# Graph attention's setup: V's token sum from column sums, V's low part through TensorE and ScalarE, V's products among the maxima

## The chip, the cores and the metric

The kernel runs on the 8 cores of one Trainium2 chip, as one program with different data layouts. The time is that of the slowest core, in microseconds (us). In all stages but the last two each core works on all 4096 tokens by itself, and nothing in the stage described here is exchanged between cores.

TensorE (PE in the profile) multiplies into PSUM; its weight loads are listed apart as PEld. VectorE (DVE), ScalarE (ACT) and GpSimd (POOL) do the rest, and SyncE (SP) issues the large transfers. The profile gives TensorE's granted clock as a share of full speed: 1.00 is 2.4 GHz and 0.50 is 1.2 GHz.

## The reference

Four blocks follow each other, each on a layer norm of x (4096 tokens, 128 features), each added to x. The third is graph attention with 2 heads of 64:

```python
q = (x @ Wq).reshape(N, HEADS, DH)
k = (x @ Wk).reshape(N, HEADS, DH)
v = (x @ Wv).reshape(N, HEADS, DV)
scores = jnp.einsum('hnd,mhd->hnm', q * SCALE, k)
...
attn = jax.nn.softmax(jnp.where(adj > 0, scores, NEG_INF), axis=-1)
sat = jnp.einsum('hnm,mhd->nhd', attn, v).reshape(N, V_DIM)
out = jnp.concatenate([sat[:SIZE_U] @ weightr, sat[SIZE_U:] @ weightd], axis=0)
out = leaky_relu(out + bias, 0.01)
```

The other blocks (a graph attention with rank-one scores, a mixture of experts, a causal self attention with a feed forward part) are the same in both kernels.

## The kernel before

`stage_layernorm` normalises x into Y (VectorE), turns it into YT with features on partitions (TensorE transposes, 4 token tiles to a chunk of 512 tokens, `NC` = 8 chunks), and ScalarE copies each chunk out of PSUM (L149). Then the block of `stage_graph_attention` starts. Its orders on all engines come from one list of due times, `schedule()`: each piece has a number, the list is sorted by it, and every engine takes the pieces of its kind in that order.

**Items.** The setup is 41 items. The first 32 ("units") are the q and k projections of a head and a chunk: one float32 product of 512 columns (L1393) into one of four PSUM banks in turn (`banks[n % PP]`: two of `pt`, then `poA`, `poB`). ScalarE copies the high half-precision part (one copy for q, L1347; two half-height ones for k, L1349 and L1350), and VectorE subtracts it to get the low part (`low_item`, L1302 and L1305). Item n waits until the low part of item n - 4 has left its bank. Items 32 to 39 are V of each chunk, token tiles on partitions (4 products with weights of YT, L1397), with a high part by ScalarE (L1354) and a low part by VectorE (L1310). Both parts lie in the tile `V`.

**The last item.** Attention treats masked and unmasked terms with a sum of V over all tokens. Item 40 makes it with 128 products of one column, one for each token tile, head and part of V (L1406), which wait for all of V. VectorE copies the sum out (`sumV`, L1316), four small products multiply it by the two output weights (L1413), and VectorE copies that into a row of `We` (L1318). The first scores wait behind it in TensorE's queue.

**Maxima.** For the first chunk of 512 queries the largest score of each row is needed ahead of the scores. A maximum is one pair of products (L1424, L1425) of 1024 keys into a slot of `pm`, and one reduction by VectorE (L1243). The 16 maxima of head 0 stand among the items; head 1's come among the first scores. After the 16th, VectorE makes the row of maxima (L1248 to L1254, L1260) and TensorE turns it (L1434).

**Scores.** A unit of scores is a key tile of a head: products L1461, L1463, and L1466 (the mask) into a bank of `pt`, an exponential by ScalarE (L1365) to float32 `ga_probs`, its low part by GpSimd (L1232), and the products with V (L1478, and L1491 to L1494 later). There are 64 units to a chunk, 512 in all. Between units ScalarE converts the next chunk's mask (L720). Its first conversion and the load of the exponential's table stand in its queue between the last V copy and the first exponential.

Of the kernel before, what the change touches and what calls it, by code (L numbers as in the profile page):

```python
# [13 lines left out]
ALU = mybir.AluOpType  # L14
# [7 lines left out]
P = 128  # L22
# [3 lines left out]
CT = 4  # L26
# [75 lines left out]
class Norm:  # L102
# [40 lines left out]
    def scalar(self, act, behind=None):  # L143
# [3 lines left out]
        for c in range(NC):  # L147
            act.wait_ge(self.turned, self.flip + c + 1)
            self.k.nc.scalar.activation(self.YT[:, c * CW:(c + 1) * CW], self.pt[:, c % 2], ACT.Copy).then_inc(self.moved, 1)  # L149
            if c >= 1 and behind is not None:  # L150
                behind(c - 1)
# [16 lines left out]
def stage_layernorm(k, tag, Y, YT, load, st=None):  # L168

    nc = k.nc  # L170
    with ExitStack() as ctx:
# [3 lines left out]
        with nc.Block() as block:  # L175
# [8 lines left out]
            @block.scalar  # L184
            def _(act):
                norm.scalar(act)
# [882 lines left out]
def stage_graph_attention(k, gm, a):  # L1069
# [15 lines left out]
    with ExitStack() as ctx:  # L1085
# [20 lines left out]
        uB = k.sb(ctx, "ga_uB", [BR, CW], F32)  # L1106
# [8 lines left out]
        ones_row = uA[0:2].bitcast(F16)[:, 0:CW]  # L1115

# [3 lines left out]
        vsum, vsum_ok = k.sem("ga_vsum"), k.sem("ga_vsum_ok")  # L1120
        converted = gm.converted
# [3 lines left out]
        ITEMS = len(units) + NC  # L1125
# [13 lines left out]
        stage_layernorm(k, "ln2", Y, YT, load, st=Pr[:, 0, 0:5 * NT].rearrange("p (i t) -> p i t", i=5))  # L1139
        with ExitStack() as ps_ctx:  # L1140
# [68 lines left out]
            with nc.Block() as block:  # L1209
# [25 lines left out]
                def _(dve):  # L1235
# [58 lines left out]
                    def low_item(n):  # L1294
# [967 lines left out]
```

## Time and profile before

| | |
|---|---|
| median of 3 runs | 1750.47 us (1748.07 to 1750.85) |
| profiled execution | 1751.66 us |
| its span, slowest core (3) | 1749.8 us |
| spans of the 8 cores | 1742.1 to 1749.8 us |
| setup of core 3, first projection to first score | 520.82 to 579.84 us of its span |
| graph attention's exponentials | 512 of 0.60 us |
| PE, DVE, ACT, POOL busy | 91%, 68%, 55%, 62% |

Times in the rows are from the start of a core's own span. Since the cores reach the setup at different times, the text also gives times from a core's first projection (L1393), written as +57.3.

### The profile page before, as it was taken

What the parts mean: (1) busy time and instruction counts of PE and PEld (TensorE: products, weight loads), DVE (VectorE), ACT (ScalarE), POOL (GpSimd) and SP (SyncE); (2) the same over time, 40 slices, a digit from 0 to 9 for tenths busy, and PEclk for the clock granted to TensorE, in tenths of its full rate; (3) what the DMA queues carried; (4) which work ended last, traced back from release to release, by engine and by line L of the source; (5) the groups of instructions that cost most, each with busy time, mean ns of one, the idle gap of its engine ahead of it and who ended that gap; (6) DMA issues with size and microseconds to landing.
All of it is one profiled execution on the core that took longest, in us unless ns stands there. A gap on an engine that the chain in (4) does not pass through costs nothing. (4 is left out here: it accounts for less than half of the span.)

```text
span 1749.8 us, 35089 instructions; the slowest of 8 cores (1742.1 to 1749.8 us)
## 1 busy us (share of the span) xinstructions
PE 1590.9 (91%) x13700; PEld 1015.5 (58%) x13700; DVE 1181.7 (68%) x2413; ACT 958.3 (55%) x1537; POOL 1088.3 (62%) x998
## 2 busy tenths in 40 slices
PE   5799999989979999999999999999987799999882
PEld 5799999975434444454445454545544366666651
DVE  4799999865669566555555655564116788888864
ACT  3455555556866455656665666565536344444441
POOL 0588788843530466777777777777864366666660
PEclk9899999987989899999999999999999799999995
DMA  8877677302210123323232323231004000000000
GB/s 253 266 210 211 196 206 205 98 18 94 86 46 20 38 97 109 97 85 109 85 109 80 103 84 109 82 107 43 1 5 129 16 1 1 1 1 1 1 1 11
DMA packets 49772, 149.57 MB, mean 85 GB/s; under 512 B 9877, under 2 KB 14037, under 8 KB 49350
## 3 DMA queue, kind: packets, MB, share of 16 engines
q1 hardware_dynamic: 48934, 145.72, 27.3%
q8 instruction: 108, 1.77, 0.4%
q0 software_dynamic: 672, 1.61, 0.4%
q14 instruction: 58, 0.48, 0.1%
HBM read 141.86 MB, written 0.26 MB: 81 GB/s over the span
## 5 line engine op out<-in xcount | busy, mean ns | idle before, releaser
L1232 POOL TENSOR_TENSOR ga_probs_lo<-ga_probs 128x512 f16<-128x512 f32 x512 | 528.3, 1054 | 248.6 <-ACT ga_probs L1365 248.1
L1365 ACT ACTIVATE ga_probs<-ga_pt 128x512 f32<-128x512 f32 x512 | 306.1, 598 | 292.4 <-PE ga_pt L1466 279.7
L1243 DVE CUSTOM_DVE_ANT_0 ga_junk<-ga_pm,ga_nm 128x1024 bf16<-128x1024 f32 x256 | 313.1, 1223 | 217.8 <-PE ga_pm L1425 177.3
L448 POOL TENSOR_TENSOR gat_logits<-gat_logits,gat_nm 128x512 f32<-128x512 f32 x192 | 261.6, 1385 | 109.6 <-DVE gat_logits L497 109.1
L1769 POOL TENSOR_TENSOR sa_probs_lo<-sa_probs 128x1024 f16<-128x1024 f32 (+2 forms) x192 | 216.5, 1141 | 125.0 <-ACT sa_probs L1895 124.5
L588 PE MATMUL gat_po<-gat_V,gat_probs 128*128 128x129 f32 x2048 | 263.4, 280 | 0.0
L1895 ACT ACTIVATE sa_probs<-sa_pt 128x1024 f32<-128x1024 f32 (+15 forms) x256 | 159.8, 625 | 177.7 <-PE sa_pt L1840 176.3
L588 PEld LDWEIGHTS gat_po<-gat_V,gat_probs 128*128 128x128 f32 x2048 | 247.7, 193 | 4.4 <-ACT gat_probs L549 1.3
L1466 PEld LDWEIGHTS ga_pt<-ga_minus,ga_nm 128*128 128x128 bf16 x2048 | 158.4, 97 | 124.1 <-issue 2.2
L1478 PE MATMUL ga_poA<-ga_probs,ga_V 128*128 128x512 bf16 x512 | 199.5, 390 | 0.2
L1466 PE MATMUL ga_pt<-ga_minus,ga_nm 128*128 128x128 bf16 x2048 | 198.9, 219 | 0.0
L1463 PE MATMUL ga_pt<-ga_qB,ga_kB 66*128 66x512 f16 x512 | 195.5, 382 | 0.0
L1461 PE MATMUL ga_pt<-ga_qA,ga_kA 128*128 128x512 f16 x512 | 195.4, 382 | 0.0
L549 ACT ACTIVATE gat_probs<-gat_logits,gat_f2s 128x512 f32<-128x512 f32 x192 | 137.5, 723 | 67.2 <-PE gat_po L588 45.4
L1494 PE MATMUL ga_poB<-ga_probs,ga_pick 128*1 128x512 bf16 x512 | 145.0, 398 | 0.0
L497 DVE SCALAR_TENSOR_TENSOR gat_logits<-gat_pr,gat_f2s,gat_rows 128x512 f32<-128x512 f32 x192 | 138.7, 741 | 8.4 <-ACT gat_rows L541 8.4
L1491 PE MATMUL ga_poB<-ga_probs_lo,ga_V 128*32 128x512 f16 x1024 | 136.9, 382 | 0.0
L1823 PE MATMUL sa_pm<-sa_KS,sa_QS 96*128 96x512 f16 x320 | 126.1, 397 | 10.1 <-PEq L1609 6.8
L1912 DVE TENSOR_REDUCE sa_mx<-sa_pm 128x1 f32<-128x512 f32 x192 | 127.5, 687 | 10.8 <-PE sa_pm L1823 7.6
L1493 PE MATMUL ga_poB<-ga_probs_lo,ga_pick 128*2 128x512 f16 x512 | 134.4, 378 | 0.0
L720 ACT ACTIVATE ga_nm<-ga_adj,ga_half 128x1024 bf16<-128x1024 int32 x112 | 127.9, 1142 | 0.0
L1851 PE MATMUL sa_po<-sa_probs,sa_Vb 128*97 128x384 bf16 (+15 forms) x512 | 107.4, 290 | 2.2 <-DVE sa_OT L1933 2.2
(371 smaller groups left out, 2729.4 us busy)
## 6 DMA issues: line engine op xcount, KB each, us to landing
gat_adj<-in_adjT SPq DMA_DIRECT2D x128, 512.0 KB, 5.1
ga_adj<-in_adj SPq DMA_DIRECT2D x128, 512.0 KB, 3.6
in2T<-in_inlayer2T SPq DMA_DIRECT2D x2, 1024.0 KB, 12.5
sa_KS<-sa_khi SPq DMA_DIRECT2D x16, 128.0 KB
sa_QS<-sa_qhi POOLq DMA_DIRECT2D x8, 128.0 KB, 3.6
sa_KS<-sa_klo SPq DMA_DIRECT2D x8, 128.0 KB
sa_causA<-in_causal_rows SPq DMA_DIRECT2D x1, 512.0 KB
sa_QS<-sa_qlo POOLq DMA_DIRECT2D x4, 128.0 KB, 4.0
```

The costliest lines, as they stand in the source:

```text
L448: pool.tensor_tensor(L[:, u % LS], L[:, u % LS], NM[:, c % 2, j], ALU.add).then_inc(masked, 1)
L588: mm = nc.tensor.matmul(po[:, c % 2, t, 0:D + 1], Pr[:, u % PSL, t * P:(t + 1) * P], g.V[:, j, :], start=(j == 0 and t % 2 == 0), stop=Fal ...
L1232: pool.tensor_tensor(Pl[:, n % PSL], Pr[:, n % PSL], high(n), ALU.subtract).then_inc(lows, 1)
L1243: dve.tensor_tensor_reduce(junk[:], pm[:, i % 2], NM[c % 2][:, q // 4, keys], 1.0, -2 * BIG, ALU.subtract, ALU.max, mx[:, c % 2, h, q // 4 ...
L1365: nc.scalar.activation(Pr[:, n % PSL], pt[:, n % 2], ACT.Exp).then_inc(probs, 1)
L1461: nc.tensor.matmul(pt[:, n % 2], kA[:, h, j * P:(j + 1) * P], qA[:, h, queries], start=True, stop=False, skip_group_check=True)
L1463: nc.tensor.matmul(pt[:, n % 2], kB[0:KB, h, j * P:(j + 1) * P], qB[0:KB, h, queries], start=False, stop=False, skip_group_check=True)
L1466: mm = nc.tensor.matmul(pt[:, n % 2, t * P:(t + 1) * P], NM[c % 2][:, t, j * P:(j + 1) * P], minus[:], start=False, stop=(t == CT - 1), sk ...
L1478: nc.tensor.matmul(poA[:], V[:, j, h, 0:2 * DH], high(n), start=(j == 0), stop=(j == NT - 1), skip_group_check=True)
L1494: nc.tensor.matmul(poB[BR - 1:BR], pick[:, 1:2], high(n), start=(j == 0), stop=(j == NT - 1), skip_group_check=True).then_inc(used, 1)
L1769: eng.tensor_tensor(Pl[:, u % PSL, :, o:OWN], Pr[:, u % PSL, :, o:OWN], high(u, o), ALU.subtract).then_inc(done, 1)
L1895: nc.scalar.activation(Pr[:, u % PSL, :, o:OWN], pt[:, u % 2, :, o:OWN], ACT.Exp).then_inc(probs, 1)
```

## The change

The diff does four things.

1. ScalarE's copies of YT in this layer norm also return the sum over their 512 columns (`accum_out`), into eight columns of `uB`. VectorE reduces them to one column (`col_sum`), and item 32 (`SUM_A`) makes the token sum of V as two one-column products with Wv. Item 33 (`SUM_B`) holds the four products with the output weights. Both stand ahead of the V items now.
2. V's low part: TensorE subtracts the high part from the bank (a product with minus the identity, `rest`), and ScalarE copies what is left.
3. Items are due 0.86 apart instead of 1, while maxima stay 2.0 apart, so that the 42 items (`V0` = 34 is the first of V) cover all 16 maxima.
4. The first scores wait for V's last low copies (`vmoved`), and the wait of the first values for the sums is gone.

```diff
@@ layer norm, ScalarE @@
-            self.k.nc.scalar.activation(self.YT[:, c * CW:(c + 1) * CW], self.pt[:, c % 2], ACT.Copy).then_inc(self.moved, 1)
+            self.k.nc.scalar.activation(self.YT[:, c * CW:(c + 1) * CW], self.pt[:, c % 2], ACT.Copy,
+                                        accum_out=None if sums is None else sums[:, c:c + 1]).then_inc(self.moved, 1)
@@ graph attention @@
+        col_sums, col_sum = uB[:, 0:NC], uB[:, NC:NC + 1]
...
-        ITEMS = len(units) + NC
+        SUM_A, SUM_B = len(units), len(units) + 1
+        V0 = len(units) + 2
+        ITEMS = V0 + NC
+        STEP = 0.86
...
-                at = [(-100 + n, "item", 0, n) for n in range(ITEMS + 1)] + [(-98.8 + n, "low_item", 0, n) for n in range(ITEMS + 1)]
+                at = [(-100 + n * STEP, "item", 0, n) for n in range(ITEMS)] + [(-98.9 + n * STEP, "low_item", 0, n) for n in range(ITEMS + 1)]
+                at += [(-98.7 + n * STEP, "rest", 0, n) for n in range(V0, ITEMS)]
@@ VectorE @@
-                        elif n < ITEMS:
-                            c = n - len(units)
-                            tiles = slice(c * CT, (c + 1) * CT)
-                            dve.wait_ge(vhigh, c + 1)
-                            dve.tensor_tensor(V[:, tiles, :, 0:DH], bank.rearrange("p (t h d) -> p t h d", t=CT, h=H),
-                                              V[:, tiles, :, DH:2 * DH], ALU.subtract).then_inc(vmoved, 1)
-                        else:
+                        elif n == SUM_A:
+                            dve.wait_ge(vsum, 1)
+                            dve.tensor_copy(sumV[:], bank[0:DH, 0:H]).then_inc(vsum_ok, 1)
+                        elif n == SUM_B:
+                            dve.wait_ge(vsum, 2)
+                            dve.wait_ge(filled, FILLED)
+                            dve.tensor_copy(We[DH:DH + 1, :, :, 0:D], bank[0:1].rearrange("p (s h o) -> p s h o", s=2, h=H)).then_inc(vsum_ok, 1)
+                        elif n == ITEMS:
                             dve.wait_ge(vmoved, NC)
                             dve.memset(poB[0:BR], 0.0).then_inc(moved_b, 1)
-                            dve.wait_ge(vsum, 1)
-                            dve.tensor_copy(sumV[:], bank[0:DH, 0:H]).then_inc(vsum_ok, 1)
-                            dve.wait_ge(vsum, 2)
-                            dve.tensor_copy(We[DH:DH + 1, :, :, 0:D], poA[0:1].rearrange("p (s h o) -> p s h o", s=2, h=H)).then_inc(vsum_ok, 1)
-
+
+                    dve.tensor_reduce(col_sum, col_sums, AX.X, ALU.add).then_inc(summed, 1)
@@ ScalarE @@
+                    def rest(n):
+
+                        c = n - V0
+                        act.wait_ge(vrest, c + 1)
+                        nc.scalar.activation(V[:, c * CT:(c + 1) * CT, :, 0:DH], banks[n % PP].rearrange("p (t h d) -> p t h d", t=CT, h=H),
+                                             ACT.Copy).then_inc(vmoved, 1)
@@ TensorE @@
+                            if n - PP >= SUM_A:
+                                pe.wait_ge(vsum_ok, min(n - PP - SUM_A + 1, 2))
+                            if n - PP >= V0:
+                                pe.wait_ge(vmoved, n - PP + 1 - V0)
...
+                        elif n == SUM_A:
+                            pe.wait_ge(summed, 1)
                             for h in range(H):
-                                for t in range(NT):
-                                    for half in range(2):
-                                        mm = nc.tensor.matmul(bank[0:DH, h:h + 1], V[:, t, h, half * DH:(half + 1) * DH], pick[:, 1:2],
-                                                              start=(h + t + half == 0), stop=(t + half == NT), skip_group_check=True)
+                                mm = nc.tensor.matmul(bank[0:DH, h:h + 1], Wv[:, h * DH:(h + 1) * DH], col_sum, start=(h == 0), stop=True,
+                                                      skip_group_check=True)
                             mm.then_inc(vsum, 1)
+                        elif n == SUM_B:
                             pe.wait_ge(late, LATE)
                             pe.wait_ge(vsum_ok, 1)
                             for h in range(H):
                                 for s in range(2):
-                                    mm = nc.tensor.matmul(poA[0:1, (s * H + h) * D:(s * H + h + 1) * D], sumV[:, h:h + 1], We[0:DH, s, h, 0:D],
+                                    mm = nc.tensor.matmul(bank[0:1, (s * H + h) * D:(s * H + h + 1) * D], sumV[:, h:h + 1], We[0:DH, s, h, 0:D],
                                                           start=(h + s == 0), stop=True, skip_group_check=True)
                             mm.then_inc(vsum, 1)
+                        else:
+                            c = n - V0
+                            for t in range(CT):
+                                mm = nc.tensor.matmul(bank[:, t * P:(t + 1) * P], YT[:, (c * CT + t) * P:(c * CT + t + 1) * P], Wv,
+                                                      start=(t == 0), stop=False, skip_group_check=True)
+                            mm.then_inc(vals, 1)
+
+                    def rest(n):
+
+                        c = n - V0
+                        if c == 0:
+                            pe.wait_ge(filled, FILLED)
+                        pe.wait_ge(vhigh, c + 1)
+                        nc.tensor.matmul(banks[n % PP], minus[:], V[:, c * CT:(c + 1) * CT, :, DH:2 * DH], start=False, stop=True,
+                                         skip_group_check=True).then_inc(vrest, 1)
...
+                        if n == 0:
+                            pe.wait_ge(vmoved, NC)
...
-                        if n == 0:
-                            pe.wait_ge(vsum_ok, 2)
```

TensorE's queue before, from the last unit to the first scores (`ga_pt`, `ga_poA`, `ga_poB` are the item banks, `ga_pm` the maxima's slots, `ga_Z` holds the weights and `ga_nm` YT):

```order
L1393 MATMUL ga_poB<-ga_nm,ga_Z 128x512
L1424 MATMUL ga_pm<-ga_kB,ga_qA 128x512
L1425 MATMUL ga_pm<-ga_kA,ga_qA 128x512
L1397 MATMUL ga_pt<-ga_Z,ga_nm 128x128 x8
...
L1434 MATMUL ga_pm<-identb,ga_ms 2x128 x4
L1397 MATMUL ga_pt<-ga_Z,ga_nm 128x128 x4
L1397 MATMUL ga_poA<-ga_Z,ga_nm 128x128 x4
L1397 MATMUL ga_poB<-ga_Z,ga_nm 128x128 x4
L1406 MATMUL ga_pt<-ga_pick,ga_V 64x1 x128
L1413 MATMUL ga_poA<-ga_We,ga_sumV 1x128 x4
L1461 MATMUL ga_pt<-ga_qA,ga_kA 128x512
```

The same queue now, at the sums and at its end (L1410 is a unit, L1448 and L1449 a maximum, L1414 and L1422 the sums, L1428 V, L1438 the product of `rest`, L1458 the turned row, L1487 the first score):

```order
L1410 MATMUL ga_poB<-ga_nm,ga_Z 128x512
L1448 MATMUL ga_pm<-ga_kB,ga_qA 128x512
L1449 MATMUL ga_pm<-ga_kA,ga_qA 128x512
L1414 MATMUL ga_pt<-ga_uB,ga_Z 64x1 x2
L1422 MATMUL ga_pt<-ga_We,ga_sumV 1x128 x4
L1428 MATMUL ga_poA<-ga_Z,ga_nm 128x128 x4
...
L1428 MATMUL ga_pt<-ga_Z,ga_nm 128x128 x4
L1438 MATMUL ga_pt<-ga_V,ga_minus 128x512
L1458 MATMUL ga_pm<-identb,ga_ms 2x128 x4
L1438 MATMUL ga_pt<-ga_V,ga_minus 128x512
L1487 MATMUL ga_pt<-ga_qA,ga_kA 128x512
```

The 128 one-column products have gone, and the four products with the output weights stand ahead of V. 13 maxima now stand ahead of the sums where 15 stood ahead of V, and three among the V items.

VectorE's queue now from the low parts of the last two units to the maxima behind the sums (L1313 a low part of k, L1251 a maximum in two instructions, L1316 and L1320 the copies of the sums):

```order
L1313 TENSOR_TENSOR ga_kA<-ga_poA,ga_kB 64x512
L1313 TENSOR_TENSOR ga_kA<-ga_poB,ga_kB 64x512
L1251 ISA ga_junk,ga_mx<-ga_pm,ga_nm 128x1024
L1251 ISA ga_mx 128x1
L1316 COPY ga_sumV<-ga_pt 64x2
L1320 COPY ga_We<-ga_pt 1x4x128
L1251 ISA ga_junk,ga_mx<-ga_pm,ga_nm 128x1024
```

The copy of the first sum stands behind the last low part and the 13th maximum; before, both copies stood behind everything else of the setup.

ScalarE's queue now at the end of the setup (L1360 V's high part, L1367 its low part, L721 the mask, L1380 exponentials):

```order
L1360 ACTIVATE ga_V<-ga_pt 128x8x64
L1367 ACTIVATE ga_V<-ga_pt 128x8x64 x2
L721 ACTIVATE ga_nm<-ga_adj,ga_half 128x1024
L1380 ACT_TABLE_LOAD
L1380 ACTIVATE ga_probs<-ga_pt 128x512 x5
```

Before, the mask and the table load followed the last high part of V, with the sums still to be made on TensorE; now they follow the last low part, for which the first scores wait.

## Rows read from the trace of the kernel before

**Rows 1.** Cores: span and mean granted clock.
```profile
core 3: 1749.8 us, clock 0.956
core 5: 1748.6 us, clock 0.959
```

**Rows 2.** Core 3, busy time of each engine in one stretch of the scores.
```profile
core 3: us, PE busy (x) PEld busy (x) DVE busy (x) ACT busy (x) POOL busy (x), PEclk, DMA share, GB/s
700.00:800.00 100.00, 99.97 (x912) 49.20 (x910) 57.25 (x102) 62.99 (x94) 75.33 (x74) 1.00 0.31 95
```

**Rows 3.** Core 3, TensorE in order of time: start, duration, instruction, count, idle before.
```profile
520.82 1.95 PE L1393 MATMUL ga_pt<-ga_nm,ga_Z 128*128 128x512 f32 x4 [0.94 <-PEq L175]
...
530.10 1.98 PE L1393 MATMUL ga_pt<-ga_nm,ga_Z 128*128 128x512 f32 x4
532.02 0.39 PE L1424 MATMUL ga_pm<-ga_kB,ga_qA 64*128 64x512 f16 x1
...
532.34 1.13 PE L1393 MATMUL ga_poA<-ga_nm,ga_Z 128*128 128x512 f32 x2
...
559.95 1.16 PE L1397 MATMUL ga_poA<-ga_Z,ga_nm 128*128 128x128 f32 x8
...
564.94 0.38 PE L1434 MATMUL ga_pm<-identb,ga_ms 128*2 128x128 bf16 x4 [1.43 <-DVE ga_ms L1254]
...
571.45 6.26 PE L1406 MATMUL ga_pt<-ga_pick,ga_V 128*64 128x1 f16 x128 [1.62 <-DVE ga_V L1310]
578.04 1.86 PE L1413 MATMUL ga_poA<-ga_We,ga_sumV 64*1 64x128 f32 x8 [0.33 <-DVE ga_sumV L1316]
579.84 0.61 PE L1461 MATMUL ga_pt<-ga_qA,ga_kA 128*128 128x512 f16 x1
```

**Rows 4.** Core 3, VectorE in order of time.
```profile
547.52 1.28 DVE L1302 SCALAR_TENSOR_TENSOR ga_qB<-ga_pt,ga_qA 64x512 f16<-64x512 f32 x2
548.72 1.21 DVE L1243 CUSTOM_DVE_ANT_0 ga_junk<-ga_pm,ga_nm 128x1024 bf16<-128x1024 f32 x1
...
560.42 1.21 DVE L1243 CUSTOM_DVE_ANT_0 ga_junk<-ga_pm,ga_nm 128x1024 bf16<-128x1024 f32 x1
...
577.75 0.15 DVE L1316 COPY ga_sumV<-ga_pt 64x2 f32<-64x2 f32 x1 [5.89 <-PE ga_pt L1406]
```

**Rows 5.** Core 3, ScalarE in order of time.
```profile
519.91 0.60 ACT L149 ACTIVATE ga_nm<-ln_pt 128x512 f32<-128x512 f32 x1 [0.42 <-PE ln_pt L161]
...
549.42 0.59 ACT L1349 ACTIVATE ga_kA<-ga_pt 64x512 f16<-64x512 f32 x1 [0.83 <-PE ga_pt L1393]
...
570.36 1.14 ACT L720 ACTIVATE ga_nm<-ga_adj,ga_half 128x1024 bf16<-128x1024 int32 x1
571.52 1.28 ACT L1365 ACT_TABLE_LOAD   x1
```

**Rows 6.** Core 0: first projection, first score, first and twelfth exponential.
```profile
517.41 1.95 PE L1393 MATMUL ga_pt<-ga_nm,ga_Z 128*128 128x512 f32 x4 [0.94 <-PEq L175]
...
574.73 0.61 PE L1461 MATMUL ga_pt<-ga_qA,ga_kA 128*128 128x512 f16 x1
...
576.23 0.60 ACT L1365 ACTIVATE ga_probs<-ga_pt 128x512 f32<-128x512 f32 x1 [8.48 <-PE ga_pt L1466]
...
593.13 0.60 ACT L1365 ACTIVATE ga_probs<-ga_pt 128x512 f32<-128x512 f32 x1 [0.29 <-PE ga_pt L1466]
```

**Rows 7.** Core 4: first projection and twelfth exponential.
```profile
516.92 1.96 PE L1393 MATMUL ga_pt<-ga_nm,ga_Z 128*128 128x512 f32 x4 [0.94 <-PEq L175]
...
591.11 0.60 ACT L1365 ACTIVATE ga_probs<-ga_pt 128x512 f32<-128x512 f32 x1 [0.29 <-PE ga_pt L1466]
```

**Rows 8.** Core 3, TensorE alone in one stretch, with the granted clock.
```profile
566.00:568.00 2.00, 2.00 (x11) 0.50 0.00 0
```

**Rows 9.** Core 0, TensorE alone in two stretches.
```profile
560.00:562.00 2.00, 0.58 (x6) 1.00 0.00 0
...
578.00:580.00 2.00, 2.00 (x11) 0.50 0.00 0
```

**Rows 10.** Core 4, TensorE alone in the same later stretch.
```profile
578.00:580.00 2.00, 2.00 (x19) 1.00 0.03 8
```

More of the change, by code:

```diff
@@ L141, in vector, with scalar @@
                               ALU.mult).then_inc(self.y_done, 1)
-    def scalar(self, act, behind=None):
+    def scalar(self, act, behind=None, sums=None):
         act.wait_ge(self.var_in, self.turn + 1)
@@ L165, in tensor, with stage_layernorm @@
                 behind(c - 1)
-def stage_layernorm(k, tag, Y, YT, load, st=None):
+def stage_layernorm(k, tag, Y, YT, load, st=None, sums=None):
     nc = k.nc
@@ L185, in _ @@
             def _(act):
-                norm.scalar(act)
+                norm.scalar(act, sums=sums)
             @block.tensor
@@ L1105, in stage_graph_attention @@
         uA = k.sb(ctx, "ga_uA", [P, CW], F32)
-        uB = k.sb(ctx, "ga_uB", [BR, CW], F32)
+        uB = k.sb(ctx, "ga_uB", [P, CW], F32)
         rd = k.sb(ctx, "ga_rd", [P, CT], F32)
@@ L1120, in stage_graph_attention @@
         vsum, vsum_ok = k.sem("ga_vsum"), k.sem("ga_vsum_ok")
+        vrest, summed = k.sem("ga_vrest"), k.sem("ga_summed")
         converted = gm.converted
@@ L1137, in load @@
             sp.dma_start(bias[:], a["bias"].rearrange("(o n) -> o n", o=1).broadcast_to([P, D])).then_inc(late, 16)
-        stage_layernorm(k, "ln2", Y, YT, load, st=Pr[:, 0, 0:5 * NT].rearrange("p (i t) -> p i t", i=5))
+        stage_layernorm(k, "ln2", Y, YT, load, st=Pr[:, 0, 0:5 * NT].rearrange("p (i t) -> p i t", i=5),
+                        sums=col_sums)
         with ExitStack() as ps_ctx:
@@ L1334, in _ @@
                             dve.wait_ge(out_done, c * H + i + 1)
-                            dve.tensor_copy(uB[:], poB[0:BR]).then_inc(moved_b, 1)
+                            dve.tensor_copy(uB[0:BR], poB[0:BR]).then_inc(moved_b, 1)
                 @block.scalar
@@ L1350, in item @@
                                 nc.scalar.activation(kB[0:DH, h, cols], bank[0:DH], ACT.Copy).then_inc(his, 1)
-                        elif n < ITEMS:
-                            c = n - len(units)
+                        elif n >= V0:
+                            c = n - V0
                             act.wait_ge(vals, c + 1)
@@ L1359, in _ @@
                             item(i)
+                        elif what == "rest":
+                            rest(i)
                         elif what == "scores":
@@ L1387, in item @@
                             pe.wait_ge(los, min(n - PP + 1, len(units)))
-                            if n - PP >= len(units):
-                                pe.wait_ge(vmoved, n - PP + 1 - len(units))
+                            if n - PP >= SUM_A:
+                                pe.wait_ge(vsum_ok, min(n - PP - SUM_A + 1, 2))
+                            if n - PP >= V0:
+                                pe.wait_ge(vmoved, n - PP + 1 - V0)
                         bank = banks[n % PP]
@@ L1447, in output @@
                                              start=(t % 2 == 0), stop=False, skip_group_check=True)
-                            mm = nc.tensor.matmul(dst, uB[:, t * P:(t + 1) * P], We[:, side, h],
+                            mm = nc.tensor.matmul(dst, uB[0:BR, t * P:(t + 1) * P], We[:, side, h],
                                                   start=False, stop=True, skip_group_check=True)
@@ L1500, in _ @@
                             item(i)
+                        elif what == "rest":
+                            rest(i)
                         elif what == "scores":
```

10 lines of the change are left out of this document (1 added, 9 removed).

## The prediction

> **What bounds the kernel now.** I read the spans of the cores first: 1749.8 us on core 3 and 1748.6 on core 5 [rows 1]. The profiled execution took 1751.66 us, so 1.86 lies outside the slowest span. The busy time by stretches comes next. Within the scores TensorE is busy 99.97 us of 100 [rows 2], so these 512 units simply follow TensorE, and what the setup gives up at their front should arrive at the end. The timeline of TensorE then shows the setup: on core 3 it lasts from 520.82 to 579.84, that is 59.0 [rows 3]; on core 0 from 517.41 to 574.73, 57.3 [rows 6].
>
> Three parts of it bound the time in turn. Among the units TensorE pays 1.92 for two items and 0.32 for a maximum (530.10, 532.02, 532.34), so 0.96 an item [rows 3]. VectorE pays 1.20 for two low parts (547.52 to 548.72) and 1.14 for a maximum, which makes 2.34 for the three, a little more than TensorE's 2.24, and at 560.42 it has finished the last low part of the units [rows 4]. Then come V's items. Last comes a plain chain: 1.62 of waiting for V's last low part, 6.26 of one-column products, 0.33 of waiting for VectorE's copy, 1.86 of small products, and the first score at 579.84 [rows 3]. From the end of V's low parts at 571.2 this tail takes about 8.6 us, and nothing but ScalarE's mask (1.14) and table load (1.28) lies beside it [rows 5].
>
> **Units.** They stay as they are, and only their mixture with maxima changes. VectorE now has 12 maxima ahead of the last low part, where it had 14. Two times 1.14 earlier than 560.42 is 558.1. The first nine items wait for ScalarE's copies anyway, so part of this falls into a wait; if one of the two counts it is 559.3. I take 558.5. TensorE needs 32 x 0.96 + 13 x 0.32 = 34.9, with its early wait of about 0.8 it is through with the units near 556.5. ScalarE's last 16 half copies from 549.42 on take 16 times 0.59 [rows 5], and they stay ahead of VectorE.
>
> **The sums.** The one-column products lose 126 of 128, and the wait ahead of them goes. But the four products of `SUM_B` wait for `sumV`, and in VectorE's queue that copy stands behind the last low part and the 13th maximum: 558.5 + 1.14 + 0.15 for the copy [rows 4] + 0.15 for the hand-over is 559.9. From 556.5 to 559.9 TensorE has next to nothing to do, some 3.4 us in which before it ran on into V. Behind it in the queue stand all V items, so ScalarE waits too.
>
> **V.** `SUM_B` costs 0.93 at full clock, half of the 1.86 that it took at 0.50. A V item is 8 passes in about 0.95 (559.95 and its row) [rows 3]. The new product with minus the identity has 512 columns in half precision; the nearest rows are the pairs of a maximum, 0.32 for two that run side by side. I take 0.22 each, with bounds of 0.16 and 0.39. Up to the last V item this makes 0.93 + 8 x 0.95 + 6 x 0.22 + 3 x 0.32 = 10.8, so 570.7. ScalarE does two copies of 0.60 [rows 5] per item, 1.2 against TensorE's 1.29, and just keeps up. The end is a chain: high copy 0.60, product with its tail 0.40, low copy 0.60, and hand-overs of about 0.5 together. The first score starts at 572.8, +52.0 against +57.3 on core 0.
>
> **What was hidden.** ScalarE's mask and table load now follow the last low copy, for which the first score waits. The first exponential comes 1.14 + 1.28 behind it, at 575.2 or +54.4. Core 0 had it at 576.23, +58.8 [rows 6]. So of 5.3 us at the first score 4.4 are left at the first exponential. The accumulating copies of the layer norm have no row; ScalarE idles 0.42 ahead of each copy [rows 5], so seven are hidden up to that excess, and the last one may cost from nothing to the 0.60 of another copy. I take 0.3: 4.1 are left. VectorE's reduction of eight columns and its low parts of V, now gone, lie in its idle time.
>
> **The clock.** Before, cores 0 and 4 both made their first scores at 0.50. Core 4 was back at 1.00 in the stretch 578 to 580, where core 0 still had 0.50 [rows 9, 10], about 3.4 us later in its own time. Twelve exponentials in, core 0 stands at +75.7 and core 4 at 591.11 - 516.92 = +74.2 [rows 6, 7]. So a stretch of 3.4 us at full clock is worth 1.5 there. Core 0's low stretch behind the first score was 6.7 long (to about 581.4), which is worth 3.0. With TensorE at full clock all through, the change would give 4.1 + 3.0 = 7.1 us.
>
> Against this stands the new pause. Core 3 shows what little it takes: after a wait of 1.43 ahead of L1434 and other short ones its clock fell among the V items, to 0.50 at 566 to 568 [rows 3, 8], and its setup was 59.0 - 57.3 = 1.7 us longer. Core 0 went through the same waits, busy 0.58 of 2 us, and stayed at 1.00 [rows 9]. A pause of 3.4 us is more than twice those, so I expect at least one such low stretch on every core, 1.7 each. The waits at the end (the last V chain, then the wait for the first exponential) may cause a second. I count one and a half, 2.6 us.
>
> The Trainium skill (TensorE: Matmul & The Clock Gate, "Why this matters for your kernels") warns of idle gaps of TensorE between bursts, after which the clock falls back. By that rule alone every core pays for the pause; core 0's stretch shows that shorter waits can go free. By the rule the sum would be the one with the low stretches, by core 0's row the 7.1.
>
> **The sum.** 7.1 - 2.6 = 4.5 for a core like core 0 or 5. Core 3 gains 1.7 more, as it loses its own low stretch, so the slowest becomes core 5: 1748.6 + 1.86 = 1750.46, which is the median of the three runs (1750.47) as well. Less 4.5 this is 1746.0. About 0.2% (3.5 us) is what a measurement of this kernel can tell from no change.
>
> **Rivals.**
> - *One or two low stretches* (the forecast), 7.1 less 1.7 to 3.4: 1743.4 + 1.7 to 1743.4 + 3.4, so 1745.1 to 1746.8. Chance 0.45.
> - *The clock holds*, as on core 0 before: 1743.4. Chance 0.12. Against it is the length of the pause.
> - *The low clock lasts into the scores*, as it does now: three or four low stretches, 5.1 to 6.8 lost, and the time is 1748.5 to 1750.2. For it: the clock now stays low for many microseconds through dense small products. Against it: V's float32 products run without a gap. Chance 0.23.
> - *The gain is given back in the scores.* TensorE's clock could fall at other waits of the first chunk when the phase of its work moves, by as much as a stretch or two: 1748 to 1750. Chance 0.12.
> - *Slower.* The pause in front of `SUM_B` brings the clock down for the whole of V: 10.8 more us of TensorE against 7.1 gained, 3.7 slower, 1754.2. It decides once the low clock lasts over 14 us in all, twice 7.1, behind the pause. The rule of the skill's page named above works this way, and its time is this one if nothing wakes the clock; core 3 came back among its V items. Chance 0.06. Worse hand-overs, such as ScalarE falling behind in V by more than 0.4 an item, add 3 us and make another 0.02.
>
> **Numbers.** Faster by over 0.2% are the first two cases, and a hundredth at the low end of the third: 0.58. Slower: 0.08. No change 0.34. The forecast's own range is 1745.1 to 1746.8; to hold 8 in 10 the range takes in the full clock and most of the third case, 1743.2 to 1749.6. The bounds of the new products (8 x 0.06 less, 8 x 0.17 more) and of the accumulating copies are within it.
>
> **What the changed profile would show.** The row of the four small products starts about +39.1, with an idle of near 3.4 ahead whose releaser is VectorE's `sumV`. V's items then take about 1.3 each at full clock, the first score starts at about +52 (+54 with one low stretch), and the first exponential 2.4 behind the last low copy. No row of one-column products is left beyond two, and the granted clock at the first scores is mostly 1.00. The prediction is wrong if the clock stays at 0.50 through V and the first scores, if ScalarE and not TensorE sets V's pace, or if cores reach the twelfth exponential early and are no earlier at the end of the scores.

## The result, and the profile after

The changed kernel took 1746.67 us, the median of 14 runs, against 1751.37 for the kernel before on the same chip (14 runs; lowest 1745.36 and 1748.07). The ratio is 0.9977 [0.9968, 0.9985]: faster by 0.23%, which is 4.0 us, or 4.7 us between the medians. The prediction was 1746.0. In many executions on the chips of the experiments below the mean clock of one die or both was lower (0.95 or less against 0.96); the ratios there still hold some of these and are wide for it, while the milestones and mean spans in the table below are of cores without it.

The profiled execution took 1746.79. Spans and clocks of three cores (as in [rows 1]):

```profile
core 4: 1745.0 us, clock 0.959
core 0: 1743.4 us, clock 0.960
core 3: 1737.9 us, clock 0.961
```

The slowest core is now core 4, and 1.8 us lie outside its span, as before. Core 3 lost 11.9 us of its span and core 0 only 2.5 (1745.9 to 1743.4), so a single core's span says little, and I compare by milestones from a core's first projection.

TensorE of core 4 in order of time (the rows that answer to [rows 3], with L1410 for a unit, L1414 and L1422 for the sums, L1428 for V, L1438 for `rest`, L1487 for the scores):

```profile
520.25 1.96 PE L1410 MATMUL ga_pt<-ga_nm,ga_Z 128*128 128x512 f32 x4 [1.03 <-PEq L176]
...
555.87 0.39 PE L1414 MATMUL ga_pt<-ga_uB,ga_Z 128*64 128x1 f32 x4
...
559.84 1.86 PE L1422 MATMUL ga_pt<-ga_We,ga_sumV 64*1 64x128 f32 x8 [3.57 <-DVE ga_sumV L1316]
561.63 2.07 PE L1428 MATMUL ga_poA<-ga_Z,ga_nm 128*128 128x128 f32 x8
...
567.33 1.16 PE L1428 MATMUL ga_pt<-ga_Z,ga_nm 128*128 128x128 f32 x8
...
574.12 0.39 PE L1438 MATMUL ga_pt<-ga_V,ga_minus 128*128 128x512 f16 x1 [0.16 <-ACT ga_V L1360]
575.20 0.39 PE L1487 MATMUL ga_pt<-ga_qA,ga_kA 128*128 128x512 f16 x1 [0.69 <-ACT ga_V L1367]
```

The one-column products take 0.39 us. Then comes a pause of 3.57, and what follows it runs at half speed: 1.86 for the small products and 2.07 for a V item, which takes 1.16 six microseconds later. At 575.20, +54.95, the first score comes 1.08 behind the last `rest`. VectorE explains the pause:

```profile
557.80 0.68 DVE L1313 TENSOR_TENSOR ga_kA<-ga_poB,ga_kB 64x512 f16<-64x512 f32 x1
558.40 1.21 DVE L1251 CUSTOM_DVE_ANT_0 ga_junk<-ga_pm,ga_nm 128x1024 bf16<-128x1024 f32 x1
559.54 0.15 DVE L1316 COPY ga_sumV<-ga_pt 64x2 f32<-64x2 f32 x1
```

The sum lies ready in its bank at about 556.3, and the copy that TensorE waits for starts at 559.54, without idle time ahead of it: it stands behind the last low part and a maximum. The granted clock of core 4 (TensorE alone: length, busy and count, clock, DMA share, GB/s), to be read beside [rows 8, 9]:

```profile
556.00:558.00 2.00, 0.27 (x4) 1.00 0.00 0
558.00:560.00 2.00, 0.16 (x1) 0.57 0.00 0
560.00:562.00 2.00, 2.00 (x9) 0.50 0.00 0
...
564.00:566.00 2.00, 2.00 (x13) 0.73 0.03 8
566.00:568.00 2.00, 2.00 (x17) 1.00 0.00 0
...
574.00:576.00 2.00, 1.19 (x9) 1.00 0.00 0
576.00:578.00 2.00, 1.12 (x9) 1.00 0.39 78
```

The clock falls to 1.2 GHz in the pause and is back at 2.4 GHz two V items later. It then stays there through the waits at the end of the setup. ScalarE's end, to be read beside [rows 5, 6]:

```profile
573.97 1.18 ACT L1367 ACTIVATE ga_V<-ga_pt 128x512 f16<-128x512 f32 x2
575.04 1.14 ACT L721 ACTIVATE ga_nm<-ga_adj,ga_half 128x1024 bf16<-128x1024 int32 x1
576.20 1.28 ACT L1380 ACT_TABLE_LOAD   x1
577.49 1.08 ACT L1380 ACTIVATE ga_probs<-ga_pt 128x512 f32<-128x512 f32 x2
...
591.88 0.60 ACT L1380 ACTIVATE ga_probs<-ga_pt 128x512 f32<-128x512 f32 x1 [0.29 <-PE ga_pt L1492]
```

Mask and table load now stand between the first score and the first exponential, which starts at +57.24. The twelfth is at +71.63; core 0 before had it at +75.7 [rows 6].

The milestones of the kernels, in us from a core's first projection. Cores with the same history of the clock agree within 0.05 to 0.2. The last three columns are the time that TensorE spent at 0.50 from the sums to the first scores; the mean of the 512th exponential, the last of the stage (in brackets the cores' extremes); and the mean difference of a core's span from the same core's in the kernel before on the same chip, over all timed executions, good to about 0.8 us (1.0 for `scalar_ahead`).

| kernel | small products | first score | twelfth exponential | at 0.50 | 512th | span |
|---|---|---|---|---|---|---|
| before | +55.5 | 57.3 (core 3: 59.0) | 75.7 (core 3: 77.35; cores 2, 4: 74.2) | 10.2 to 17.1 | 776.3 (774.3 to 778.3) | |
| changed | +39.6 | 55.75 (core 1: 54.1; core 4: 54.95) | 72.44 (70.83; 71.63) | 6.8 (3.4 on core 1) | 773.0 (770.9 to 774.1) | -3.3 (`changed_again`) |
| `sums_last` | at the end | 57.4 to 57.8 | 75.95 (core 3: 74.5) | 13.7 (core 3: 10.2) | 776.9 | +0.4 |
| `low_by_vector` | +39.6 | 53.9 / 55.5 | 70.9 / 72.6 | 6.8 / 10.2 | 773.2 | -3.6 |
| `step_one` | +41.0 (core 1: 42.5) | 55.8 (57.3) | 72.48 (73.96) | 6.8 | 773.4 (772.6 to 774.1) | -2.2 |
| `pause_filled` | +39.6 | 52.57 | 69.27 | none | 770.2 | -6.4 |
| `sums_early` | +26.7 | 50.3 | 66.98 | none | 768.3 (767.1 to 769.4) | -7.0 |
| `scalar_ahead` | +39.6 | 55.7 / 54.1 | 71.2 / 69.6 | 6.8 / 3.4 | 771.7 (770.5 to 774.9) | -4.2 |
| `early_and_ahead` | +26.7 | 53.5 | 69.0 | 3.4 | 769.8 (769.1 to 771.0) | -7.2 |
| `early_low_by_vector` | +26.7 | 50.7 | 67.7 / 69.0 | 3.4 / 6.8 | 769.2 (767.8 to 770.1) | -7.5 |
| `table_early` | +26.7 | 50.27 | 65.76 | none | 767.0 (766.7 to 769.5) | -10.4 |

The 512th exponential of core 0, before and changed:

```profile
1294.03 0.60 ACT L1365 ACTIVATE ga_probs<-ga_pt 128x512 f32<-128x512 f32 x1 [0.29 <-PE ga_pt L1466]
```

```profile
1290.47 0.60 ACT L1380 ACTIVATE ga_probs<-ga_pt 128x512 f32<-128x512 f32 x1 [0.29 <-PE ga_pt L1492]
```

That is +776.6 and +773.4. The gain is 3.3 at the twelfth exponential on most cores, 3.4 in the mean of the eight, and 3.3 in the mean at the 512th: what the setup gives arrives at the end of the scores.

### The profile page after: what moved, and what is told of

It reads as the page before. It is cut to its first block and busy times, and to the rows that moved or that the text cites. A ratio compares the mean times of both kernels' runs of the same rounds, so it can differ in the third digit from the quotient of the medians.

```text
span 1745.0 us, 34725 instructions; the slowest of 8 cores (1737.9 to 1745.0 us)
## 1 busy us (share of the span) xinstructions
PE 1568.1 (90%) x13441; PEld 1007.4 (58%) x13584; DVE 1177.6 (67%) x2406; ACT 960.6 (55%) x1553; POOL 1087.8 (62%) x998
## 5 line engine op out<-in xcount | busy, mean ns | idle before, releaser
L1251 DVE CUSTOM_DVE_ANT_0 ga_junk<-ga_pm,ga_nm 128x1024 bf16<-128x1024 f32 x256 | 313.2, 1223 | 223.1 <-PE ga_pm L1449 181.1
L1380 ACT ACTIVATE ga_probs<-ga_pt 128x512 f32<-128x512 f32 x512 | 305.5, 597 | 283.8 <-PE ga_pt L1492 271.3
L1487 PE MATMUL ga_pt<-ga_qA,ga_kA 128*128 128x512 f16 x512 | 194.9, 381 | 10.5 <-issue 4.2
L1502 PE MATMUL ga_poA<-ga_probs,ga_V 128*128 128x512 bf16 x401 | 156.4, 391 | 0.3
L1849 PE MATMUL sa_pm<-sa_KS,sa_QS 96*128 96x512 f16 x320 | 126.3, 397 | 10.2 <-PEq L1635 6.9
L721 ACT ACTIVATE ga_nm<-ga_adj,ga_half 128x1024 bf16<-128x1024 int32 x112 | 127.7, 1140 | 0.0
## 6 DMA issues: line engine op xcount, KB each, us to landing
in2T<-in_inlayer2T SPq DMA_DIRECT2D x2, 1024.0 KB, 10.4
```

The costliest lines, as they stand in the source:

```text
L1251: dve.tensor_tensor_reduce(junk[:], pm[:, i % 2], NM[c % 2][:, q // 4, keys], 1.0, -2 * BIG, ALU.subtract, ALU.max, mx[:, c % 2, h, q // 4 ...
L1380: nc.scalar.activation(Pr[:, n % PSL], pt[:, n % 2], ACT.Exp).then_inc(probs, 1)
L1487: nc.tensor.matmul(pt[:, n % 2], kA[:, h, j * P:(j + 1) * P], qA[:, h, queries], start=True, stop=False, skip_group_check=True)
L1502: nc.tensor.matmul(poA[:], V[:, j, h, 0:2 * DH], high(n), start=(j == 0), stop=(j == NT - 1), skip_group_check=True)
```

## The experiments

Each diff is against the changed kernel.

**`sums_last`: the token sum made at the end from V, as before; everything else of the change stays.**

```diff
-        SUM_A, SUM_B = len(units), len(units) + 1
-        V0 = len(units) + 2
+        SUM_A, SUM_B = -1, -1
+        V0 = len(units)
...
+                        elif n == ITEMS:
+                            pe.wait_ge(vmoved, NC)
+                            for h in range(H):
+                                for t in range(NT):
+                                    for half in range(2):
+                                        mm = nc.tensor.matmul(bank[0:DH, h:h + 1], V[:, t, h, half * DH:(half + 1) * DH], pick[:, 1:2],
```

> The changed kernel, but the token sum of V is made as before, by 128 one-column products behind all of V; V's low part through TensorE and ScalarE and the closer items stay. Theory (the gain is the short sum that leaves the end of the setup, less the pause and the low clock that its place among the items costs): no pause at the 32nd unit, V runs from about +37 to +49, then 6.2 + 0.3 + 1.9 of sums, the first score at about +57 to +58 and the twelfth exponential at +75 to +76, as before: the time of the kernel before within 0.1%. Rival (V's low part off VectorE and V among the maxima make the gain): the first score at +54 to +56 and about 4 us less than before.

Measured: 1.0025 [0.9968, 1.0082] of the time of before, lowest run 1749.46 against 1748.29. TensorE of core 0, whose first projection is at 516.12:

```profile
564.48 5.75 PE L1433 MATMUL ga_pt<-ga_pick,ga_V 128*64 128x1 f16 x128 [0.89 <-ACT ga_V L1371]
570.56 1.86 PE L1440 MATMUL ga_poA<-ga_We,ga_sumV 64*1 64x128 f32 x8 [0.33 <-DVE ga_sumV L1325]
573.85 0.59 PE L1505 MATMUL ga_pt<-ga_qA,ga_kA 128*128 128x512 f16 x1 [0.90 <-issue]
```

The tail of [rows 3] is back, and with it 13.7 us of low clock that begin in the one-column products. The twelfth exponential is where it was before (75.95 against 75.7), and so is the span (+0.4). So V's low part by TensorE and ScalarE, and the closer items, give nothing by themselves: the gain comes from taking the sum out of the end.

**`low_by_vector`: V's low part by VectorE again; the sums stay ahead of V.**

```diff
-                at += [(-98.7 + n * STEP, "rest", 0, n) for n in range(V0, ITEMS)]
...
+                        elif n < ITEMS:
+                            dve.tensor_tensor(V[:, tiles, :, 0:DH], bank.rearrange("p (t h d) -> p t h d", t=CT, h=H),
+                                              V[:, tiles, :, DH:2 * DH], ALU.subtract).then_inc(vmoved, 1)
```

> The changed kernel, but V's low part is taken by VectorE again (eight subtractions, no product with minus the identity and no second copy by ScalarE). Theory (the low part by TensorE and ScalarE gains nothing, and costs the cover of ScalarE's mask and table load at the end): first score at +54 to +55 against +55.7, first exponential at +56, about 1.5 us before the changed kernel's, and 0.5 to 2 us faster than the changed kernel. Rival (VectorE was too loaded for it): 1 to 3 us slower than the changed kernel, with TensorE waiting for VectorE's subtractions.

Measured: 1.0008 [0.9951, 1.0065]. The first exponential comes 1.3 to 1.6 earlier than in the changed kernel (+55.1 and +56.4), the twelfth at the same time. TensorE of core 1 (start 517.75) and its clock behind the wait:

```profile
573.28 0.39 PE L1492 MATMUL ga_pt<-ga_qA,ga_kA 128*128 128x512 f16 x1 [2.16 <-DVE ga_V L1324]
```

```profile
574.00:576.00 2.00, 2.00 (x12) 0.63 0.40 160
576.00:578.00 2.00, 2.00 (x10) 0.51 0.00 0
```

ScalarE is free earlier, since mask and table load no longer stand behind eight low copies. But TensorE waits 2.16 for VectorE, whose last low part stands behind maxima and the row made of them, and another low stretch eats what was won. Part 2 of the change is a draw here (spans 3.6 and 3.3 shorter than before): it exchanges this wait for 2.3 us of ScalarE.

**`step_one`: items 1.0 apart again.**

```diff
-        STEP = 0.86
+        STEP = 1.0
```

> The changed kernel with items due 1.0 apart instead of 0.86, so that 15 maxima again stand ahead of the sums and only one behind. Theory: the two more maxima of VectorE push the copy of the first sum 2 x 1.14 back, the small products start at about +42 instead of +39.6, V has 0.6 less TensorE work, and the kernel is 1 to 2 us slower than the changed one. Rival (the spreading is what makes the gain): 3 to 4 us slower, back at the kernel before. Second rival (nothing): equal to the changed one within 0.5 us.

Measured: 0.9998 [0.9953, 1.0043], twelfth exponential 72.48 against 72.44 on seven cores, 73.96 on core 1. On core 0 (start 515.25):

```profile
556.26 1.86 PE L1422 MATMUL ga_pt<-ga_We,ga_sumV 64*1 64x128 f32 x8 [3.85 <-DVE ga_sumV L1316]
```

More maxima ahead of the sums make them 1.4 later, and fewer maxima among the V items give the same back. On seven cores the spacing is worth nothing in either direction. Core 1 loses 1.5, with its small products at +42.5 and the same low stretches behind them, and the mean span gains 2.2 on before where the changed kernel gains 3.3 on another chip, so a small loss is possible.

**`pause_filled`: three float32 products of 512 columns, which nothing reads, ahead of the wait for `sumV`.**

```diff
                         elif n == SUM_B:
+                            for i in range(3):
+                                nc.tensor.matmul(bank, Wq[:, 0], YT[:, i * CW:(i + 1) * CW], start=True, stop=True)
```

> The changed kernel with three more float32 products of 512 columns (projection weights times YT, into the bank of the small products, which overwrite them; nothing reads them) in the pause ahead of the small products, 2.9 us of TensorE. Only extra work is added. Theory (the pause brings the clock down, and that costs 2.7 us): the granted clock holds 1.00 through V, the small products take 0.95 instead of 1.7, the first score comes at +52.5 to +53.5, and the kernel is 2 to 3 us faster than the changed one. Rival (the clock falls for another reason, such as the maxima's small products): clock and times as in the changed kernel, or slower by what the products overrun the pause.

Measured: 1.0011 [0.9965, 1.0056], lowest run 1744.13; the ratio is too wide to tell. The trace is not. TensorE of core 3 and its clock:

```profile
554.91 2.84 PE L1419 MATMUL ga_pt<-ga_nm,ga_Z 128*128 128x512 f32 x6
558.56 1.03 PE L1424 MATMUL ga_pt<-ga_We,ga_sumV 64*1 64x128 f32 x8 [0.81 <-DVE ga_sumV L1316]
...
571.54 0.39 PE L1489 MATMUL ga_pt<-ga_qA,ga_kA 128*128 128x512 f16 x1 [0.69 <-ACT ga_V L1367]
```

```profile
556.00:558.00 2.00, 1.75 (x5) 1.00 0.00 0
558.00:560.00 2.00, 1.44 (x12) 1.00 0.00 0
```

The small products start at the same +39.6 with the same releaser, now at 1.03 instead of 1.86. The first score comes at +52.57, 3.2 earlier than with 6.8 us of low clock, and the twelfth exponential 3.2 earlier too. Since nothing but idle time was replaced, all 3.2 are the price of the clock. They arrive: the 512th exponential is at 770.2 against 773.3 on cores with two low stretches, and the mean span is 6.4 below before, where `changed_again` has 3.3.

**`sums_early`: the two items of the sums at places 20 and 24, among the units, so that their copies meet VectorE with less queued and TensorE has units to do meanwhile.**

```diff
-        SUM_A, SUM_B = len(units), len(units) + 1
+        SUM_A, SUM_B = 20, 24
...
+        def unit(n):
+
+            return n - (n > SUM_A) - (n > SUM_B)
```

> The changed kernel with the two sum items moved from places 32 and 33 to places 20 and 24 among the units, so that VectorE's copy of the first sum has three units to hide behind and TensorE goes from the units into V without a pause. Theory (the pause and the low clock behind it cost the changed kernel some 6 us at the first score): no idle of over 1 us in the setup, granted clock 1.00 through V, first score at +48 to +50 against +55.7, twelfth exponential at +65 to +67 against +72.4, 5 to 7 us faster than the changed kernel. Rival (ScalarE, which holds k's copies until +37.5 and then two per V item, sets V's pace once the pause is gone): first score at +51 to +52, with ScalarE busy throughout, and only 3 us gained, as in the kernel whose pause was filled.

Measured: 0.9961 [0.9929, 0.9993], lowest run 1741.55 against 1749.42 of before. Core 7 (start 519.87):

```profile
546.60 1.03 PE L1427 MATMUL ga_pt<-ga_We,ga_sumV 64*1 64x128 f32 x8
...
570.17 0.39 PE L1492 MATMUL ga_pt<-ga_qA,ga_kA 128*128 128x512 f16 x1 [0.69 <-ACT ga_V L1371]
```

```profile
568.00:570.00 2.00, 1.32 (x10) 1.00 0.00 0
```

No wait is left ahead of the small products, no low stretch in the setup of any core, and the first score is at +50.3: 5.4 ahead of the changed kernel, of which 3.2 are the clock and 2.3 the pause itself. At the 512th exponential 4.7 of it are left, 4.1 in the second pair of runs below; part of the rest goes to a low stretch among the scores, described in the next section.

**`scalar_ahead`: mask and table load moved in front of V's remaining copies** (a one-element exponential loads the table ahead of the first V copy; the mask follows that copy).

```diff
+                            if c == 0:
+                                nc.scalar.activation(tiny[:], half[:], ACT.Exp, scale=0.0)
...
+                            if c == 0:
+                                gm.to_mask_act(nc, act, QN, NM[1], half[:])
```

> The changed kernel, with ScalarE's work at the end of the setup moved ahead: a dummy exponential of one column in the pause (so that the table is loaded there) and the next chunk's first mask behind the first V copy. Theory (mask and table load delay the first exponential): first score as before at +55.7, first exponential at +57.2 instead of +58.0, twelfth 0.8 earlier. Rival (TensorE's clock or order takes it back): first exponential earlier, twelfth where it was.

Measured: 1.0015 [0.9956, 1.0074]; the twelfth exponential 1.2 earlier (71.2, and 69.6 on cores with one low stretch). ScalarE of core 1 (start 520.12):

```profile
557.67 1.28 ACT L1362 ACT_TABLE_LOAD   x1
...
576.73 0.60 ACT L1386 ACTIVATE ga_probs<-ga_pt 128x512 f32<-128x512 f32 x1 [0.93 <-PE ga_pt L1498]
```

The table load fits into the pause and the mask beside V at low clock. The first exponential now waits for TensorE, 0.93, and not TensorE for it. So mask and load cost 1.2 to 1.4 of exposed time in the changed kernel.

**`early_and_ahead`: both of the last two edits.**

> Both edits: sums at places 20 and 24, and ScalarE's table load and mask ahead. Theory: first score at +49 to +51 (the 2.4 us of ScalarE now lie within V, where it is nearly full), first exponential 1.0 to 1.6 behind the first score instead of 2.3; within 1 us of the kernel with the sums early. If ScalarE sets V's pace, this one is the slower of the two by up to 1.5 us.

Measured: 0.9954 [0.9916, 0.9993], but the trace contradicts the sum of the two: first score at +53.5, 3.2 later than in `sums_early`. Core 0 (start 514.92), L1449 being `rest`:

```profile
557.14 0.38 PE L1449 MATMUL ga_poA<-ga_V,ga_minus 128*128 128x512 f16 x1 [2.00 <-ACT ga_V L1368]
```

```profile
558.00:560.00 2.00, 1.92 (x8) 0.55 0.46 113
560.00:562.00 2.00, 2.00 (x12) 0.60 0.37 150
```

Without the pause in front of V there is no gap for the table load: V's copies stand behind it, the second of them behind the mask too, TensorE waits 2.00 for the first, and the clock falls on all eight cores for 3.4 us. An edit that was free beside a stall costs at the first score once that stall is gone. At the end little of this is left: the 512th exponential is 1.5 later than in `sums_early` and 0.6 later than in `sums_early_again`, and the spans are alike (-7.2 and -7.0).

**`early_low_by_vector`: `sums_early` with V's low part by VectorE.**

> Sums at places 20 and 24, and V's low part by VectorE again. Theory (V's low part through TensorE and ScalarE gains nothing of itself): TensorE has 8 x 0.22 less and ScalarE 8 x 0.6 less, the mask and the table load lie beside the last subtractions; first score at +46 to +48, first exponential at +49, twelfth at +63 to +65, 1 to 3 us faster than with the sums early alone. Rival (VectorE is the full engine and the low part belongs elsewhere): first score later than with the sums early alone, with TensorE waiting for VectorE's subtractions or for the row of maxima.

Measured: 0.9968 [0.9922, 1.0014]. Core 1 (start 515.55):

```profile
566.27 0.61 PE L1497 MATMUL ga_pt<-ga_qA,ga_kA 128*128 128x512 f16 x1 [2.16 <-DVE ga_V L1328]
```

```profile
564.00:566.00 2.00, 0.11 (x2) 0.92 0.38 111
566.00:568.00 2.00, 1.73 (x8) 0.50 0.40 152
```

Once more VectorE is what TensorE waits for at the end of V, and the clock falls in the wait or right behind it. With the sums early, V's low part by TensorE and ScalarE is worth 0.7 to 2.0 at the twelfth exponential (66.98 against 67.7 and 69.0). That it is worth anything at the end is not shown: the 512th exponential has 769.2 against 768.3 and 769.2 in the two runs of the sums early, and the mean span is 7.5 below before, against 7.0.

**`changed_again`, `sums_early_again`, `table_early`: on one chip the changed kernel, `sums_early`, and `sums_early` with only the table load moved, to a place among the units (ahead of item 14) where ScalarE has time.** `sums_early_again` is `sums_early` unaltered.

```diff
+                        if (what, i) == ("item", 14):
+                            act.wait_ge(filled, FILLED)
+                            nc.scalar.activation(tiny[:], half[:], ACT.Exp, scale=0.0)
```

> The changed kernel itself, unaltered, beside the next two on one chip. Theory: about 4 us less than the kernel before, the granted clock at 0.50 for one or two stretches of 3.4 us from the pause on, the twelfth exponential at +70.8 to +72.5. Rival (the gain seen so far was the luck of a few runs): no difference from the kernel before.

> The kernel with the sums at places 20 and 24 once more, beside the changed one: twelfth exponential at +67.0 with the clock at 1.00 throughout the setup, and 4 to 6 us less than the changed kernel, 8 to 10 less than the kernel before. Rival (what the setup gains is lost in the scores to the clock): twelfth at +67.0 and only 1 to 3 us less than the changed kernel.

> Sums at places 20 and 24, and the exponential's table loaded among the q copies of the units, where ScalarE idles, by a dummy exponential of one column; the mask stays where it is. Theory (the table load delays the first exponential by its 1.28): first score at +50.3 as with the sums early alone, first exponential at +51.3 instead of +52.6, twelfth 1 to 1.3 us earlier at +65.7 to +66, clock at 1.00. Rival (the load pushes the units back, as it did V when it stood there): first score 0.5 to 1.3 later and the twelfth where it was.

| kernel | ratio to before | median | lowest |
|---|---|---|---|
| before | | 1752.82 | 1749.57 |
| `changed_again` | 0.9966 [0.9933, 0.9999] | 1750.15 | 1747.02 |
| `sums_early_again` | 0.9949 [0.9921, 0.9976] | 1745.25 | 1743.11 |
| `table_early` | 0.9954 [0.9919, 0.9990] | 1744.51 | 1740.19 |

The milestones of `changed_again` and `sums_early_again` repeat those of the first runs (first scores at 55.7 or 54.1, and at 50.3). ScalarE and TensorE of `table_early`, core 0 (start 518.78):

```profile
534.94 1.28 ACT L1378 ACT_TABLE_LOAD   x1
...
568.89 1.14 ACT L721 ACTIVATE ga_nm<-ga_adj,ga_half 128x1024 bf16<-128x1024 int32 x1
569.92 0.59 ACT L1388 ACTIVATE ga_probs<-ga_pt 128x512 f32<-128x512 f32 x1
```

```profile
569.04 0.39 PE L1496 MATMUL ga_pt<-ga_qA,ga_kA 128*128 128x512 f16 x1 [0.69 <-ACT ga_V L1372]
```

The first exponential follows 0.9 behind the first score, where it was 2.3 behind, and the twelfth is at +65.76: 6.7 ahead of the changed kernel and about 10 ahead of before. This is the best version. The 512th exponential is at 767.0 in the mean against 769.2 in `sums_early_again`. It beats the kernel before by 0.46% [0.10, 0.81]. Over the changed kernel its lead is 6.8 us by the lowest runs and 5.6 by the medians of the same chip. Between it and `sums_early_again` the ratios don't decide; the mean spans say 3.0 us (10.4 against 7.4 below before). Of this 1.2 is the table load; most of the rest is a low stretch among the scores that seven cores of `sums_early_again` have and one of `table_early`.

## Why the prediction held, and which of its terms did not

- **The small products at +39.1 behind a pause of 3.4, released by VectorE's `sumV`.** Right: +39.6 and 3.57. The half microsecond is VectorE, whose last low parts came later than I had put them.
- **V's items and the end of V at full clock, 12.9 from the small products to the first score.** Right: `pause_filled`, at 1.00 throughout, has 571.54 - 558.56 = 13.0, and the first score at +52.57 against the +52.0 of the prediction, the difference being the start.
- **Low clock: one and a half stretches, 2.6 us.** The mechanism is shown by `pause_filled`. Its size was mis-set: on seven of the eight cores (four in `changed_again`) it is two stretches, 6.8 us, which cost 55.75 - 52.57 = 3.2; one costs 1.6. And the possible second stretch was put in the wrong place. The waits at the end (0.69 and 1.02, TensorE busy 1.19 and 1.12 of 2 us) left the clock at 1.00 on each of the sixteen cores read, eight of the changed kernel and eight of `changed_again`. Both stretches come with the pause: they begin behind its end, on core 4 within it.
- **The Trainium skill's rule** (TensorE: Matmul & The Clock Gate, "Why this matters for your kernels"), that idle gaps between bursts make the clock fall back, describes what the runs show: 0.50 behind the pause of 3.57, 1.00 with the pause filled. Waits of 2.00 and 2.16 did the same in the experiments.
- **Mask and table load exposed, first exponential 2.4 behind the last low copy.** Right: 2.3 behind it and behind the first score (577.49 - 575.20). `table_early` and `scalar_ahead` take 1.4 of it away.
- **Full clock in the first scores, worth 3.0.** Mis-sized: from the first to the twelfth exponential it is 14.4 now and 16.9 on core 0 before [rows 6], so 2.5. I had scaled a row of cores 4 and 0, whose 1.5 for one stretch did not double for two.
- **Accumulating copies, 0.3.** Too much: each has a second instruction of 0.19, which lies in the idle time ahead of the next copy. The last copy starts 1.00 ahead of the first projection, where it was 0.91 before [rows 3, 5], so 0.09 is exposed.

```profile
519.25 0.60 ACT L149 ACTIVATE ga_nm<-ln_pt 128x512 f32<-128x512 f32 x1 [0.33 <-PE ln_pt L162]
519.75 0.19 ACT L149 ACTIVATION_READ_ACCUMULATOR ga_nm<-ln_pt 128x1 f32 x1
```

- **The sum.** 4.5 predicted for a core like core 0. Core 0 gains 3.3 at the twelfth exponential and 3.3 at the 512th, and the mean of the eight cores 3.4 and 3.3. The terms say why it is less: the full clock was counted 0.5 too high, the low stretches 0.6 too low, and the start of the small products 0.5 too early. `changed_again`, on another chip, is 2.7 ahead of before between the medians and 3.3 in the mean span. On the chip of the prediction the ratio says 4.0 and the medians 4.7. What lies between these and 3.3 no trace here explains, so that 1746.67 came out this close to 1746.0 is partly luck.
- **The slowest core.** Core 5 was predicted, and it is core 4. Its first projection comes at 520.25, 3 to 5 us behind the other cores', so its place in the order is made ahead of the setup. Core 3 gains 1.6 more than core 0 at the twelfth exponential (77.35 to 72.43), for the 1.7 predicted.
- **Rivals.** A clock that stays low into the scores, and a V that runs at low clock throughout, both fall: the clock was back at +47 at the latest, 7.2 us behind the end of the pause. That the gain is given back in the scores falls for the mean of the cores, but its mechanism is real on single ones, as the next paragraph shows.
- **What I missed** is how much the change left lying: 5.4 us at the first score by the place of two items, and 1.2 by the place of one table load. Several expectations of experiments failed too. I had not seen that TensorE would wait for V's copies behind the table load in `early_and_ahead`, nor that VectorE would hold up the end of V in `early_low_by_vector` (first score at +50.7, expected at +46 to +48). `low_by_vector` was to be 0.5 to 2 us faster than the changed kernel, `step_one` 1 to 2 us slower; the twelfth exponential shows neither, but for core 1 of `step_one`.

One thing in the scores moves the cores apart. Near +150, between the first and the second chunk, TensorE waits 1.69 and then 0.58 for VectorE's row of maxima. On some cores the clock falls behind this wait for 3.4 us (for 6.8 on one core of `scalar_ahead` and one of `table_early`), on others it does not. `sums_early_again` has both; the first lines are of core 4, the last of core 2, which has the same two waits:

```profile
663.42 0.38 PE L1463 MATMUL ga_pm<-identb,ga_ms 128*2 128x128 bf16 x4 [1.69 <-DVE ga_ms L1266]
```

```profile
666.00:668.00 2.00, 2.00 (x14) 0.50 0.04 8
```

```profile
666.00:668.00 2.00, 1.45 (x18) 1.00 0.04 8
```

Such a stretch costs 1.5 to 2.3 us: the 512th exponential of core 2 is at 767.9, that of the seven others at 769.3 to 769.4. The changed kernel has it on core 4, which was 0.8 ahead of core 0 at the twelfth exponential and is 0.7 behind it at the 512th. In `changed_again` the four cores with only one low stretch in the setup have it, and so the 1.6 that they had won is gone at the 512th (773.1 to 773.3 on all eight). Why the same wait lowers the clock on one core and not on another stays open.

## What to carry to other kernels

A small result that a chain waits for should be made where the engines that copy it have little queued and the engine that waits has other work, not at the boundary of two phases. Price a pause of TensorE twice, as the time itself and as what the lowered clock costs behind it; a few products that nothing reads, put into the pause, show the second part by itself. Then follow the gain to the end of the next phase, since a later wait can lower the clock again on some cores. When one engine's tail is shortened, look at what another engine did beside it (here a mask and a table load), and after each such move look again, because the gap that hid it may be gone.

## What the runs showed of the hardware that was not expected

- TensorE's one-column products count as busy in the profile, 5.75 to 6.26 us for 128, and yet the clock falls during them, and stays at 0.50 for 10 to 14 us, the dense half-precision scores behind them included. Behind the pause of 3.57, with float32 products following, it is back after 3.4 or 6.8 us.
- Waits of 2.00 and 2.16 us were each followed by a low stretch (`early_and_ahead`, `low_by_vector`, `early_low_by_vector`), and in the kernel before one of 1.43 with other short ones on core 3 [rows 3, 8]. Waits of 0.69 and 1.02 with 1.1 to 1.2 us of work in each 2 us were not. One of 1.69 near +150 was on some cores and not on others (seven and one in `sums_early_again`).
- A low stretch of 3.4 us cost 1.6 us at the first score, two cost 3.2: about half their length, where TensorE sets the pace. On core 4, whose low clock began 1.6 us before the pause ended, two cost 2.4.
- An activation with an accumulated sum issues a second instruction of 0.19 us on ScalarE.
